# A selective scan whose preparation runs 17 units ahead, with delta formed by ScalarE

## What was changed

The scan stage is written anew unit by unit, without the pairs and their special last pair.

- Unit b prepares unit b + 17 instead of b + 16; unit 0 prepares units 16 and 17. A chunk's projection is thereby closed in the last unit but one of the chunk before, and copied after the first exponential of the last.
- `delta` is no longer a sum of two tiles on GpSimd: softplus(v + bias) is formed as ln(exp(v + bias_low) + exp(-bias_high)) + bias_high, with bias_high = relu(bias) and bias_low = bias - bias_high, by three operations of ScalarE. Abs and Relu go.
- The parameters (bias, A, D, convolution) are loaded for all 16 blocks at the head of the stage and -exp(A_log) is formed once, instead of for each unit.
- TensorE forms dt of unit b + 2 in step 13 of unit b, and ScalarE reads it in step 1 of unit b + 1; before, it was formed in step 0 and read in step 4 of the same unit. The first unit of a chunk (and unit 1) still have theirs formed in step 0 of the unit before and read in step 4.
- The queue of transfers stores B and C of the next chunk early in the last unit and broadcasts three groups of B directly behind.

```diff
-            def abs_step(s, b_p1):
-                act.wait_ge(S["v_done"], b_p1)
-                nc.scalar.activation(mag[:], v[:], ACT.Abs, bias=par[:, s, 0:1]).then_inc(S["abs_done"], 1)
...
-            def relu_step(s, b_p1):
-                act.wait_ge(S["abs_done"], b_p1)
-                nc.scalar.activation(v[:], v[:], ACT.Relu, bias=par[:, s, 0:1]).then_inc(S["relu_done"], 1)
+            def exp_step(b):
+                act.wait_ge(S["v_done"], b + 1)
+                nc.scalar.activation(mag[:], v[:], ACT.Exp, bias=decay(b, BIAS_LOW)).then_inc(S["mag_done"], 1)
+            def ln_step(b):
+                act.wait_ge(S["mag_done"], b + 1)
+                nc.scalar.activation(mag[:], mag[:], ACT.Ln, bias=decay(b, ONE)).then_inc(S["ln_done"], 1)
+            def delta_step(b):
+                act.wait_ge(S["ln_done"], b + 1)
+                if b:
+                    act.wait_ge(S["du_done"], b)
+                nc.scalar.activation(delta[:, b % 2], mag[:], ACT.Identity, bias=decay(b, BIAS_HIGH)
+                                     ).then_inc(S["delta_done"], 1)
...
# ScalarE, within unit(b), for n in range(NS), behind da
-                    read_at, abs_at, exp_at, ln_at, relu_at, ud_at = (7, 8, 10, 10, 10, 11) if late else (4, 5, 7, 8, 5, 10)
+                    if n == 0 and b % DB == DB - 1 and nxt:
+                        proj_copy(b // DB + 1)
+                    late = b == 0 or (b + 1) % DB == 0
+                    if nxt and n == (4 if late else 1):
+                        dt_read(b + 1)
+                    if nxt and n == (5 if late else 4):
+                        exp_step(b + 1)
+                    if nxt and n == (7 if late else 5):
+                        ln_step(b + 1)
+                    if nxt and n == (8 if late else 6):
+                        delta_step(b + 1)
...
+        NORMAL = dict(into=(0, 2), diag=1, copy=7, conv=5, xc=10, proj=11)
+        EARLY = dict(into=(0, 2), diag=1, copy=5, conv=5, xc=8, proj=8)
+        LATER = dict(into=(8, 10), diag=6, copy=11, conv=11, xc=12, proj=13)
+        def inputs_of(b):
+            if b == 0:
+                return [(DB, EARLY), (DB + 1, LATER)]
+            return [(b + DB + 1, NORMAL)] if b + DB + 1 < NU else []
+        SKIP, DT_AT = 11, 13
...
# TensorE, within unit(b)
+                    early = b + 2 < NU and (b + 2) % DB
+                    late = b == 0 or (b + 1) % DB == 0
+                    if n == 0 and late and b + 1 < NU:
+                        pe.wait_ge(S["dt_read"], b + 1)
+                        if b:
+                            pe.wait_ge(S["xc_copied"], min(b + DB + 1, NU) + 2)
+                        dt_matmul(b + 1)
+                    if n == DT_AT and early:
+                        pe.wait_ge(S["dt_read"], b + 2)
+                        pe.wait_ge(S["xc_copied"], min(b + DB + 2, NU) + 2)
+                        dt_matmul(b + 2)
...
# GpSimd
-                nc.gpsimd.tensor_scalar(u[:, s], xc[:, s], 10.0, -10.0, ALU.min, ALU.max).then_inc(S["pre_step"], 1)
-                pool.wait_ge(S["ln_done"], b + 1)
-                pool.wait_ge(S["relu_done"], b + 1)
-                pool.wait_ge(S["exp_done"], b * NS + 1)
-                nc.gpsimd.tensor_tensor(delta[:, s], v[:], mag[:], ALU.add).then_inc(S["pre_step"], 1)
+                nc.gpsimd.tensor_scalar(u[:, s], xc[:, s], 10.0, -10.0, ALU.min, ALU.max).then_inc(S["u_done"], 1)
+                pool.wait_ge(S["u_done"], b + 1)
+                pool.wait_ge(S["delta_done"], b + 1)
                 nc.gpsimd.tensor_tensor(du[:, s], delta[:, s], u[:, s], ALU.mult).then_inc(S["du_done"], 1)
...
+            def unit(b):
+                nxt = b + 1 < NU
+                weigh_b(b, 2)
+                if nxt:
+                    clip_v(b + 1)
+                weigh_c(b, 0)
+                weigh_b(b, 3)
+                weigh_c(b, 1)
+                if nxt:
+                    scan_input(b + 1)
+                weigh_c(b, 2)
+                if nxt:
+                    weigh_b(b + 1, 0)
+                weigh_c(b, 3)
+                if nxt:
+                    weigh_b(b + 1, 1)
...
# SyncE, the transfers of unit(b), last unit of a chunk
+                if b + 2 < NU:
+                    hold(sp, S["du_done"], b + 1, S["passed"])
+                    load_p(b + 2)
+                if at == DB - 1 and more:
+                    store_bc(k + 1)
+                    if not first:
+                        hold(sp, S["in_mm"], b + 1, S["passed"])
+                        load_hn(k + 1)
+                hold(sp, S["yT_copied"], b + 1, S["passed"])
+                sp.dma_start(yT_d[b], y_out[:, (b + 1) % 2]).then_inc(S["stored"], LOAD)
+                if at == DB - 1 and more:
+                    hold(sp, S["bc_stored"], (k + 2) * LOAD, S["passed"])
+                    for g in range(3):
+                        broadcast(k + 1, 0, g)
+                for a, _ in inputs_of(b):
+                    store_x(a)
+                    if first and a % DB == DB - 1 and a + 1 < NU:
+                        hold(sp, S["in_mm"], a + 1, S["passed"])
+                        load_hn(a // DB + 1)
```

More of the change, by code:

```diff
@@ L604, in h_slot, with state_of, decay @@
             return h[:, VN.index(n) % 2]
[L607 to L613, removed]
+        def state_of(b, n):
+            i = (b % DB) * NS + n
+            return state[:, i:i + 1]
+        def decay(b, n):
+            return prm[:, b % DB, n:n + 1]
         x_at = 0 if rev else HALO
@@ L617, in stage_scan @@
         tap_at = [HALO - k if rev else k for k in range(TAPS)]
[L620 to L632, removed]
@@ L655, in stage_scan, with stored_to @@
+        def stored_to(b):
+            return (DB * (2 if first else 1) + sum(stores_of(i) for i in range(b + 1))) * LOAD
         block = sc.block()
@@ L665, in load_hn, with load_a @@
                              ).then_inc(S["hn_loaded"], LOAD)
-            def load_a(s, db, k, with_win=True):
-                if first and with_win:
-                    load_win(s, db)
+            def load_a(s, db, k):
                 if first:
@@ L684, in load_b @@
[L684 to L689, removed]
-                hold(sp, S["proj_copied"], k + 1, S["passed"])
[L692 to L711, removed]
+            def load_p(b):
+                sp.dma_start(wdt[:, b % 2], wdt_d[b % DB]).then_inc(p_in[b % 2], LOAD)
+                sp.dma_start(xc[:, b % 2], xc_d[b]).then_inc(p_in[b % 2], LOAD)
+            def store_bc(k):
+                hold(sp, S["proj_copied"], k + 1, S["passed"])
+                sp.dma_start(bc_d[k], proj[R:XO, :]).then_inc(S["bc_stored"], LOAD)
@@ new lines, in broadcast @@
+            def broadcast(k, c, g):
+                b = k * DB - 1
+                if k and c == 0:
+                    hold(sp, S["w_done"], b * NS + g * G + G, S["passed"])
+                elif k:
+                    in_v, in_p = (sum(n < (g + 1) * G for n in ns) for ns in (VN, PN))
+                    hold(sp, S["hc_done"], b * NV + in_v + 2, S["passed"])
+                    hold(sp, S["hp_done"], b * NP + in_p + NP, S["passed"])
+                dst, sem = ((bcast_b, b_loaded), (bcast_c, c_loaded))[c]
+                src = bc_d[k:k + 1, c * NS + g * G:c * NS + (g + 1) * G].rearrange("o n t -> (o n) t")
+                sp.dma_start(dst[:, g * G:(g + 1) * G], src.partition_broadcast(P)).then_inc(sem[g], LOAD)
@@ new lines, in store_x, with store_xc, before_scan @@
+            def store_x(a):
+                if first:
+                    hold(sp, S["in_copied"], a + 3, S["passed"])
+                    sp.dma_start(x_pad_d[ds(a % DB * P, P), ds(col(a // DB), T)],
+                                 x[:, a % 2, x_at:x_at + T]).then_inc(S["stored"], LOAD)
+            def store_xc(a):
+                hold(sp, S["xc_copied"], a + 3, S["passed"])
+                sp.dma_start(xc_d[a], xc_out[:, a % 2]).then_inc(S["stored"], LOAD)
+            def before_scan(j, end=False):
+                n = 2 if first else 1
@@ L712, in pair @@
                 for s in range(2):
-                    if not b and first and not end:
-                        hold(sp, S["in_mm"], ma * 2 + s + 1, S["passed"])
+                    if first and not end:
+                        hold(sp, S["in_mm"], j * 2 + s + 1, S["passed"])
                         load_win(s, j * 2 + s + 2)
@@ L730, in pair @@
[L730 to L748, removed]
-                                         z_out[:, s]).then_inc(S["stored"], LOAD)
@@ L762, in between @@
-            def between():
-                for s in range(2):
-                    load_p(s, s, s)
-                for s in range(2):
-                    load_b(s, s, s)
-                broadcast(0, hn_chunk=1 if first else 0)
+                    if first:
+                        hold(sp, S["in_copied"], db + 3, S["passed"])
+                        sp.dma_start(x_pad_d[ds(db * P, P), ds(col(0), T)],
```

(196 more changed lines are left out.)

488 lines of the change are left out of this document (140 added, 348 removed).

## What the kernel has to compute

```python
xz = (hidden_states @ in_proj_w.T).transpose(0, 2, 1)
x, z = jnp.split(xz, 2, axis=1)
# one direction (the backward one takes x[:, :, ::-1]):
xc = conv_general_dilated(x, conv_w, depthwise, 4 taps) + conv_b
x_dbl = xc @ xproj_w.T                       # 64 columns for dt, 16 for B, 16 for C
dt = x_dbl[..., :64] @ dtproj_w.T + dtproj_b
xc = jnp.clip(xc, -10.0, 10.0)
dt = jnp.clip(dt, 1e-05, 1.0)
delta = jax.nn.softplus(dt + dtproj_b)
A = -jnp.exp(A_log)
# scan over the tokens
h = jnp.exp(delta * A) * h + (delta * xc) * B
y = (h * C).sum(n) + xc * D
```

## Where the time went without the edit

| | before |
|---|---|
| median of 3 runs, us | 9101.86 (9100.14 to 9117.18) |
| profiled execution, us | 9099.73, span 9098.0 |
| TensorE busy | 7307.7 us, 80% |
| VectorE busy | 7591.4 us, 83% |
| ScalarE busy | 5136.9 us, 56% |
| GpSimd busy | 7126.5 us, 78% |
| granted TensorE clock, mean | 0.898 |
| DMA | 846.36 MB, 638671 packets |

### One profiled run, no edit

One profiled execution on the slowest core, in us unless ns is written; L12 is line 12 of the kernel. 1 busy time (PEld: TensorE's weight loads), 2 busy tenths in 40 slices (PEclk: granted clock), 3 DMA queues, 4 the chain that ended last, 5 costly groups with the idle time before them and its releaser, 6 DMA issues. The chain is left out here.

```text
span 9098.0 us, 109772 instructions
## 1 busy us (share of the span) xinstructions
PE 7307.7 (80%) x28632; PEld 4211.5 (46%) x28632; DVE 7591.4 (83%) x8365; ACT 5136.9 (56%) x12485; POOL 7126.5 (78%) x3329
## 2 busy tenths in 40 slices
PE   7468888888888888865588888888888887769999
PEld 3243454444545444444244444544454544434444
DVE  7932999999999999999299999999999999944443
ACT  3643666666666666666266666666666666620000
POOL 1212999999999999999299999999999999941110
PEclk9679989999999999976799999999999998879999
DMA  3263131313131313110323232323232323144442
GB/s 83 59 184 125 62 107 61 111 61 107 63 108 59 108 62 108 61 67 20 100 70 117 75 115 71 119 71 117 74 116 71 119 71 103 52 145 138 136 138 81
DMA packets 638671, 846.36 MB, mean 93 GB/s; under 512 B 210320, under 2 KB 357776, under 8 KB 620688
## 3 DMA queue, kind: packets, MB, share of 16 engines
q1 hardware_dynamic: 638096, 839.98, 28.5%
HBM read 586.47 MB, written 253.28 MB: 92 GB/s over the span
## 5 line engine op out<-in xcount | busy, mean ns | idle before, releaser
L1112 POOL TENSOR_TENSOR fwd_w<-fwd_du,fwd_bcast_b 128x2048 f32<-128x2048 f32 x504 | 2277.9, 4531 | 3.6 <-DMA fwd_bcast_b<-bc 3.6
L1112 POOL TENSOR_TENSOR bwd_w<-bwd_du,bwd_bcast_b 128x2048 f32<-128x2048 f32 x504 | 2277.0, 4530 | 1.5 <-DMA bwd_bcast_b<-bc 1.5
L1185 DVE TENSOR_TENSOR_SCAN fwd_h<-fwd_da,fwd_state,fwd_w 128x512 f32<-128x512 f32 x1536 | 1886.1, 1273 | 14.8 <-issue 14.8
L1185 DVE TENSOR_TENSOR_SCAN bwd_h<-bwd_da,bwd_state,bwd_w 128x512 f32<-128x512 f32 x1536 | 1885.4, 1272 | 14.7 <-issue 14.7
L910 PE MATMUL bwd_yT<-all_ident,bwd_hc 128*128 128x128 f32 x6144 | 977.3, 303 | 545.5 <-DVE bwd_hc L1197 544.1
L910 PE MATMUL fwd_yT<-all_ident,fwd_hc 128*128 128x128 f32 x6144 | 974.1, 299 | 537.7 <-DVE fwd_hc L1197 536.3
L1027 ACT ACTIVATE bwd_da<-bwd_delta,bwd_aneg 128x512 f32<-128x512 f32 x2048 | 1402.1, 685 | 1.4 <-POOL bwd_delta L1098 1.4
L1027 ACT ACTIVATE fwd_da<-fwd_delta,fwd_aneg 128x512 f32<-128x512 f32 x2048 | 1401.3, 684 | 1.6 <-POOL fwd_delta L1098 1.4
L910 PEld LDWEIGHTS bwd_yT<-all_ident,bwd_hc 128*128 128x128 f32 x6144 | 770.2, 154 | 894.1 <-DVE bwd_hc L1197 754.7
L910 PEld LDWEIGHTS fwd_yT<-all_ident,fwd_hc 128*128 128x128 f32 x6144 | 758.7, 152 | 886.8 <-DVE fwd_hc L1197 795.3
L1197 DVE TENSOR_TENSOR fwd_hc<-fwd_h,fwd_bcast_c 128x512 f32<-128x512 f32 x1536 | 981.6, 673 | 124.7 <-ACT fwd_state L1000 123.4
(11 more groups left out here) (178 smaller groups left out, 10257.1 us busy)
## 6 DMA issues: line engine op xcount, KB each, us to landing
bwd_win<-winx SPq DMA_DIRECT2D x128, 512.0 KB, 3.5
fwd_win<-winz SPq DMA_DIRECT2D x128, 512.0 KB, 4.0
yT<-bwd_y_out SPq DMA_DIRECT2D x129, 256.0 KB, 2.0
yT<-fwd_y_out SPq DMA_DIRECT2D x129, 256.0 KB, 2.0
fwd_x<-x_pad SPq DMA_DIRECT2D x128, 257.5 KB, 2.7
n_xin<-x SPq DMA_DIRECT2D x64, 512.0 KB, 4.1
x_pad<-bwd_x SPq DMA_DIRECT2D x128, 256.0 KB, 3.0
xc<-bwd_xc_out SPq DMA_DIRECT2D x128, 256.0 KB, 2.0
```

Of the source, the lines that this page charges most:

```text
L1112: nc.gpsimd.tensor_tensor(w[:, g], du[:, s].unsqueeze(1).to_broadcast([P, G, T]), bcast_b[:, g * G:(g + 1) * G], ALU.mult).then_inc(S["w_d ...
L1185: nc.vector.tensor_tensor_scan(flip(h_slot(n)), flip(da[:, n % 2]), flip(w[:, n // G, n % G]), state_at(j, s, end, n), ALU.mult, ALU.add). ...
```

## Measured

The edit saved 3.1% of the run time.

The changed kernel takes 8823.57 us, median of 4 runs (8818.83 to 8825.33), beside 9106.01 us for the kernel before on the same chip, median of 4. The ratio is 0.9689, 95% interval 0.9675 to 0.9702: 282 us less. The forecast was 8850, between 8775 and 8935.

What follows compares the result with a forecast made beforehand. The prediction took GpSimd to set the pace at 27.07 us per scan unit, with VectorE's 25.99 us the limit after the change; 9102 - 276 - 40 + 65 = 8851 us, predicted as 8850, between 8775 and 8935.

Steps and rivals of the forecast that it cites:

- GpSimd's unit becomes 25.7 us and VectorE with 25.99 is the limit: Scan units: without the sum GpSimd falls from 27.07 to about 25.7 us, leaving VectorE's 25.99 us as the limit.
- The saving of 27.07 - 25.99 us in each of 256 units, 276 us: Both scan directions, 128 units each: every unit shrinks from GpSimd's 27.07 to VectorE's 25.99 us, 276 us in all.
- taking the sum off GpSimd makes VectorE the limit by itself: Scan units: removing v + mag, 1.36 us start to start on GpSimd, leaves VectorE as the limit, worth 276 us.
- TensorE only as a risk of the new order: Scan units: TensorE or ScalarE, newly ordered, holds VectorE to 27.5 us, about 9210 us; slower by over 0.2% given 0.04.
- Reading dt in the second step and the exponential three steps later ends ScalarE's wait of 1.4 us for the clip: Mid-unit on ScalarE: the earlier read gives GpSimd time to clip dt, so the wait of about 1.4 us should go.
- Half of the 81 us that GpSimd idled at chunk ends comes back: 14 chunk ends: GpSimd idles 81 us in all; with the projection finished a unit earlier, 40 us is credited.
- the load of the hidden states as a risk: Chunk ends: the next chunk's hidden states have less than a unit to arrive; no separate size given.
- 15 us for the heads of the stages: Stage heads: parameter loads and a first unit with two preparations were to cost 15 us.
- 50 us of ScalarE stalls that stay: Scan units: short ScalarE stalls of 0.2 us per unit were to remain, costing 50 us.

## Looking back

### Why the prediction was right, and where its mechanism was not

**The main cause of the measured 282 us.** Two limits lay close together, and the change removed both; neither alone would have done it. The first was GpSimd. In steady units of 27.07 us it set the pace, and its sum of v and mag, 1.27 us and a gap, was the excess over VectorE's 25.99. With the sum put back on GpSimd into the changed kernel the unit was 27.00 us and the kernel took 9031 us, 207 us more than the 8824 without it. The second stood behind it: TensorE's clock. With the sum still on ScalarE, but dt formed by TensorE in the first of a unit's 16 steps (there is one per state) instead of in step 13 of the unit before, the kernel took 9070 us, 246 us more. TensorE has little to do in a unit's last steps, and the granted clock then fell to half just as the input projection began (6.32 us for a half of it that takes 3.60 at full clock). ScalarE waited for the projection (217.9 us over 110 units backward), and VectorE for ScalarE's decays (130.3 us over 61 units, up to 3.5 us in one). The units without a slow projection took 26.0 us, the others 27.6 or 29.3. With the matmul of dt in step 13 TensorE has work there, and the clock fell at another place: it was 0.80 and 0.77 from 3092 to 3100 us, and 1.00 when the input projection began at 3102. That it is the clock, and not dt's place in the queue, is shown by the same kernel with dt late and a matmul of zeros in step 13: 8847 us. What fixes the spot where the clock falls instead was not tried.

**GpSimd's unit becomes 25.7 us and VectorE with 25.99 is the limit: right as an outcome.** 25.84 and 25.98 us were measured, and VectorE is busy 114.00 of 114 us in a backward stretch. The saving of 27.07 - 25.99 us in each of 256 units, 276 us, was sized right too: with the measured 25.98 it is 279. Its premise held forward, where the units away from the chunk ends took 27.06 us in the mean. Backward they took 27.18, since the slow projection already showed there, in 31 of 104 such units.

**That taking the sum off GpSimd makes VectorE the limit by itself: wrong, and the number was saved by luck.** The forecast counted on nothing but GpSimd's relief for its 276 us, and that came in only because the change, for another reason, also moved dt on TensorE. In the old order without the sum (delta then lacks v) the kernel took 8997 us, 100 less than the kernel before beside it, and not 276. The forecast named TensorE only as a risk of the new order, and gave the old order's TensorE no cost. A unit of the kernel before already shows the effect: dt takes 2.07 us and the first half of the projection 6.50, and ScalarE waits 2.58 us for it.

```profile
2780.21 2.07 PE L799 MATMUL bwd_dt_ps<-bwd_proj,bwd_wdt 64*128 64x512 f32 x2
2782.21 6.50 PE L807 MATMUL bwd_in_ps<-bwd_hn,bwd_win 128*128 128x512 f32 x8
...
2793.06 0.60 ACT L970 ACTIVATE bwd_x<-bwd_in_ps 128x512 f32<-128x512 f32 x1 [2.58 <-PE bwd_in_ps L807]
```

One thing stays open here: with dt late in the new order the kernel took 9070 us, 73 more than the old order without the sum, and no run separates what makes the slow units longer there (27.6 and 29.3 against 27.1 and 28.8 us).

**Reading dt in the second step and the exponential three steps later ends ScalarE's wait of 1.4 us for the clip: wrong as a cause.** With ScalarE's reads back in steps 4, 5, 7 and 8 and only TensorE's part moved, the kernel took 8809 us, no more than the changed one. The 178.2 us that ScalarE waited forward were GpSimd's lateness showing on ScalarE, and most of them went with it: 67.7 us over 37 units are left in the changed kernel. With the sum put back on GpSimd they were back at 258.5 us over 107 units, although dt was still read early.

**Half of the 81 us that GpSimd idled at chunk ends comes back: too much in total, with one direction right.** Backward the ends all but vanish; a chunk behind the first takes 415.6 to 417.5 us against 16 x 25.98 = 415.7. The backward scans got 171 us shorter, some 32 more than 128 steady units of 1.09 us less give; about 26 of these lie in the three units around each chunk's end. Forward the ends got dearer: a chunk takes 422.1 to 425.7 us, 6 to 10 over 415.7, where before it was about 437 us against 16 x 27.07 = 433. The forward scans got 105 us shorter, 35 less than the steady units give. The forecast named the load of the hidden states as a risk, for its own arrival. It did harm as what stands in front of B in the transfer queue: with the load moved behind the broadcasts of B, the kernel took 8768 us.

**15 us for the heads of the stages: not seen.** Before, VectorE waited 20.7 and 22.0 us in a direction's first unit, since ScalarE's diagonals, which hold the convolution's taps, waited for parameters that were queued behind the broadcasts (22.7 us in one wait). The change takes that wait away and brings others, in a first unit with two preparations: that unit took 47.2 us before and 50.5 after backward, 48.4 and 46.7 forward, so about even.

**50 us of ScalarE stalls that stay: the term that was mis-sized.** Away from the heads and ends a unit of the changed kernel takes 25.99 us in the mean, so VectorE waits for next to nothing. All else together gave nothing: 171 + 105 = 276 us of shorter scans against 279 from the steady units, where the forecast had 40 - 15 = 25 us of gain. The 50 us of stalls that weren't there outweigh it, and the forecast came out 27 us too high. So errors of opposite sign made part of the closeness too.

### What to carry to other kernels

Here two engines ran within 5% of each other, 27.07 and 25.99 us a unit, and a third limit stood just behind. Work taken off the slower engine was worth 100 us alone and 282 with that limit gone: test the relief alone, in the old order, before crediting it. Look at the granted clock in stretches of a few us and not as a mean: it was 0.92 in the backward scans of both the changed kernel and the one with dt formed at a unit's head, and 246 us lay in where the low stretches fell. A matmul placed in a slack stretch of TensorE, even one that computes nothing, can be worth more than its cost when long matmuls that others wait for come next: here 223 us, 9070 against 8847.

### What the runs showed of the hardware

With dt formed at a unit's head, the clock fell to half behind gaps of 2.56 and 1.86 us, with transposes and one pair of other matmuls between them. It stood at 0.59 and 0.56 from 3094 to 3102 us, with TensorE busy throughout, and at 1.00 from there. A matmul of zeros, 1.02 us for its two instructions, was enough to move the fall away from the projection. A projection matmul of 128x512 took about 0.6 us at full clock and 1.1 at half. GpSimd's sum of two 128x512 tiles took 1.27 us, and 1.04 us with one operand a column broadcast along the row. An unchanged pair of scans on VectorE, 2.46 us in the kernel before, stands with 2.51 us in the one after, while the next instruction still starts 2.37 us behind its start: where the rows show no idle time, start to start is the measure, not the mean of one.
